# Two heads' attention scores as row tiles of the TensorE array, in the last layer of a four-layer cross-attention stack

## The chip, the cores and the metric

The kernel runs on one core of one Trainium2 chip. The metric is the device time of one launch in microseconds. TensorE (PE) multiplies, VectorE (DVE), ScalarE (ACT) and GpSimd (POOL) do element work, SyncE (SP) starts the transfers.

## The reference

Four attention layers follow each other on a stream `x` of 2 batches x 256 rows x 128 features, with a context of 2 x 512 x 128. Layer 0 has one head and a residual. Layer 1 has 16 heads of self-attention with a linear distance bias, 16 heads of cross-attention and a gated feed-forward, each with a layer norm. Layer 2 has 16 heads of cross-attention between normed inputs and a feed-forward. The last layer is the one that is changed:

```python
qh = (q @ Wq + bq).reshape(B, Lq, H, D)        # H = 16 heads, D = 64
kh = (k @ Wk + bk).reshape(B, Lk, H, D)        # Lq = 256, Lk = 512
vh = (v @ Wv + bv).reshape(B, Lk, H, D)
attn = jnp.einsum('bqhd,bkhd->bhqk', qh, kh) / temperature
attn = jnp.where(mask[:, None, :, :], -jnp.inf, attn)
attn = jax.nn.softmax(attn, axis=-1)
out = jnp.einsum('bhqk,bkhd->bqhd', attn, vh).reshape(B, Lq, H * D)
out = out @ Wfc + bfc
out = out + q                                  # then a layer norm
```

All arithmetic is float32.

## The kernel before

Everything is kept transposed: features on the 128 partitions, rows along the free axis. The attention work of all layers is one list of units. A unit is one head and one block of 128 query rows; there are 64 in the last layer (2 batches, 2 blocks, 16 heads). A tick handles one unit per stage of a pipeline. In tick t, PE issues `scores` of unit t (L488), the four transposes of the probabilities of unit t-2 (`turn`, L496) and, when unit t-4 ends a group, the group's `values_product` (L516) and the transpose of its reciprocals (L523). In the last layer a group is two heads, so the values product comes in odd ticks. DVE takes the masked scores and their maximum (L646), the reciprocals (L664, L666), the copy of every second unit's transposes (L654) and the product that normalises a group (L674), two groups behind. ACT takes the exponential (L804), the other copies (L813) and the copy of the transposed reciprocals (L819).

Buffers set the waits. `ps_s` has two banks: scores of unit n need the maximum of unit n-2 (in the layer before, its exponential). `ps_t` has two banks as well. `ps_o` is one bank, so a values product waits until the last group is normalised (`attn_ready`). All engines work through their own queues in the order of the loop.

Heads of the last layer are 64 wide, so a chunk of 128 partitions of the projected keys (`keys3`, L344) holds two heads. A head is picked out of its chunk on the query side: a copy of the projected queries, multiplied by a column of ones and zeros (`hm64`), has zeros in the partitions of the other head, and the product contracts over all 128 partitions. There is such a copy per head and batch. The projection `q3_proj` (L569) makes four chunks at a time, `q3_bias` (L736) brings them to `q_all`, DVE cuts heads 0 and 1 (`q3_heads`, L732) and GpSimd the other 14 (`cut_head`, L906). Since `q_all` has room for four chunks, the second `q3_bias` waits until GpSimd has cut the first eight heads (`heads_are_cut`).

The values products already use column tiles: the two heads of a group (four of 32 columns in the layers before) go to different columns of the array by `tile_position`, one product after another in the program.

Work between layers (projections, norms, feed-forward) is spread over the ticks of the next batch's units: `GLUE` lists the steps in order, `HOPS` gives each step a distance in ticks from the one before, and `_stretch` widens the distances to fill the 26 ticks there are. For batch 0 the queries of the last layer are made while batch 1 is in the layer before; for batch 1, while batch 0 is in the last layer. `HEADS_READY` and `POOL_HEADS` hold the counts that `scores` waits for.

Of the kernel before, what the change touches and what calls it, by code (L numbers as in the profile page):

```python
# [26 lines left out]
ALU = mybir.AluOpType  # L27
# [3 lines left out]
P = 128  # L31
B, SQ, SK = 2, 256, 512
NQ, NC = B * SQ, B * SK
H = 16
HD = P // H
HW = 64
# [139 lines left out]


def q3(r):
    return [("PE", "q3_proj", r), ("DVE", "q3_bias", r, 0), ("DVE", "q3_bias", r, 1)] + (
        [("DVE", "q3_heads", i) for i in range(2)] if r == 0 else [])  # L180


GLUE = {
# [30 lines left out]
HEADS_READY = {}  # L214
POOL_AT = [[] for _ in range(NT)]
POOL_HEADS = {}
_k = 0
for _s in SLOTS:
    _last = max(t for t, u in enumerate(TICKS) if u and u.slot is _s)
    _steps = GLUE[_s.layer]  # L220
    _from = _last + NORM_LAG + 1
    _times = times(_steps)
    _next = "sx23-"["0sx23".index(_s.layer)]
    _stretch = 1 if _s.layer == "0" else (H * SQ // P - (_from - _last)) / (_times[-1] + 1)
    for _step, _time in zip(_steps, _times):
        if (_s.layer, _s.b) == ("3", B - 1):
            _t = NT - 1 if _step[1:] != ("fc", 0) else _last + PV_LAG
        else:
            _t = _from + int(_time * _stretch)
        GLUE_AT[_t].append((_k, _step, _s.b))  # L230
        _k += 1
        if _step[-1] == 1 and (_step[1] in ("q_heads", "q3_heads") or _step[1:3] == ("q3_bias", 1)):
            if _step[1] != "q3_bias":
                HEADS_READY[_next, _s.b] = _k

            _heads = range(FIRST_HEADS[_next] if _step[1] != "q3_bias" else H // 2, H // 2 if _step[1] == "q3_heads" else H)
            POOL_AT[_t] += [(_k, _s.b, _next, _h) for _h in _heads]
            for _h in _heads:
                POOL_HEADS[_next, _s.b, _h] = len(POOL_HEADS) + 1

# [72 lines left out]
def program(nc, first_w, rest_w, early_w, cols, bv_rows, bv3_row, x_t, ctx_t, dist, mask, out):  # L313
    ctx = ExitStack()
    with ctx:
# [150 lines left out]
        def _(pe):  # L466
            def scores(u):
                s = u.slot
                if u.first and s.layer != "s":
                    pe.wait_ge(prep, PREP_READY[s.layer, s.b])  # L470
                if u.first and s.layer != "0":
                    pe.wait_ge(glue, HEADS_READY[s.layer, s.b])
                if u.qt == 0 and (s.layer, s.b, u.h) in POOL_HEADS:
                    pe.wait_ge(heads_cut, POOL_HEADS[s.layer, s.b, u.h])
                if u.n >= 2:

                    if UNITS[u.n - 2].slot.bias:
                        pe.wait_ge(max_ready, u.n - 1)
                    else:
                        pe.wait_ge(exp_ready, u.n - 1)  # L480
                q = q_heads[:, s.b, u.h, u.qt * P:(u.qt + 1) * P]
                if s.layer == "0":
                    q = q_all[:, s.b, u.qt * P:(u.qt + 1) * P]
                if s.layer in k_stack:
                    q, k = q_split_heads[:, s.b, u.h, u.qt * P:(u.qt + 1) * P], k_stack[s.layer][:, u.h // GH, :]
                else:
                    k = keys3(u.h // 2) if s.layer == "3" else keys[s.layer]
                pe.matmul(ps_s[:, u.n % 2, 0:s.keys], q, k[:, s.b * s.keys:(s.b + 1) * s.keys],  # L488
                          start=True, stop=True).then_inc(scores_ready, 1)

# [117 lines left out]
                if step[0] == "PE":  # L608
                    prep_step(k, step)
            for t in range(NT):  # L610
                if TICKS[t]:
                    scores(TICKS[t])
                u = tick(t - TURN_LAG)
                if u:
                    turn(u)
                u = tick(t - PV_LAG)
                if u and u.n in GROUP_OF_END:
                    values_product(GROUP_OF_END[u.n])
                for k, step, b in GLUE_AT[t]:
                    if step[0] == "PE":  # L620
                        glue_step(k, step, b)
                for k, step in PREP_AT[t]:
                    if step[0] == "PE":
                        prep_step(k, step)

        @block.vector
        def _(dve):
# [49 lines left out]
            def glue_step(k, step, b):  # L677
# [13 lines left out]
                elif name == "q_scale":  # L691
                    heads_are_cut(dve, k)
                    for g in (2 * args[1], 2 * args[1] + 1):
                        part = ps_g[:, g // 2, g % 2 * SQ:(g % 2 + 1) * SQ]
                        if args[0]:
                            ins = dve.tensor_scalar(q_all[:, g, :], part, col(args[0], g), float(HD) ** -0.5, ALU.add, ALU.mult)
                        else:
                            ins = dve.tensor_scalar(q_all[:, g, :], part, float(HD) ** -0.5, None, ALU.mult)
                elif name == "q_split":

                    at = slice(args[0] * 2 * SQ, (args[0] + 1) * 2 * SQ)
                    ins = dve.tensor_tensor(q_flat[:, at].bitcast(F32R), q_flat[:, at], q_lo.bitcast(F32), ALU.subtract)
                elif name == "out_residual":
                    ins = dve.scalar_tensor_tensor(x[:, of(b)], ga[:, 0:SQ], col(args[0]), x[:, of(b)], ALU.add, ALU.add)
                elif name == "scale":
                    ins = dve.scalar_tensor_tensor(stream[args[1]][:, of(b)], ga[:, 0:SQ], col(args[0]), rstd[:, :],
                                                   ALU.mult, ALU.mult)
                elif name == "shift":
                    ins = dve.tensor_scalar(stream[args[1]][:, of(b)], stream[args[1]][:, of(b)], col(args[0]), None, ALU.add)
                elif name in ("ffn_bias", "mlp_bias"):  # L710
                    heads_are_cut(dve, k)
                    for i in range(2):
                        c = 2 * args[0] + i
                        ins = dve.tensor_scalar(hidden[:, c * SQ:(c + 1) * SQ], ga[:, i * SQ:(i + 1) * SQ],
                                                col("b12" if name == "ffn_bias" else "b1", c), None, ALU.add)
                elif name == "ffn_gate":
                    for i in range(2):
                        at = slice(i * SQ, (i + 1) * SQ)
                        ins = dve.scalar_tensor_tensor(scratch[:, at], gb[:, at], col("b12", CH + 2 * args[0] + i),
                                                       scratch[:, at], ALU.add, ALU.mult)  # L720
                elif name == "q_heads":
                    n = FIRST_HEADS["s" if args[0] == "hm8s" else "x"] // 2
                    for h in range(args[1] * n, (args[1] + 1) * n):
                        if args[0] == "hm32":
                            ins = dve.tensor_scalar(q_split_heads[:, b, h, :], q_all[:, h // GH, :].bitcast(F32R),  # L725
                                                    col("hm32", h % GH), None, ALU.mult)
                        else:
                            ins = dve.tensor_scalar(q_heads[:, b, h, :], q_all[:, 0, :], col(args[0], h), None, ALU.mult)  # L728
                elif name == "q3_heads":
                    n = FIRST_HEADS["3"] // 2  # L730
                    for h in range(args[0] * n, (args[0] + 1) * n):
                        ins = dve.tensor_scalar(q_heads[:, b, h, :], q_all[:, h // 2, :], col("hm64", h % 2), None, ALU.mult)  # L732
                elif name == "q3_bias":
                    heads_are_cut(dve, k)
                    for i in (2 * args[1], 2 * args[1] + 1):
                        ins = dve.tensor_scalar(q_all[:, i, :], ps_g[:, i // 2, i % 2 * SQ:(i % 2 + 1) * SQ],  # L736
                                                col("bq3", 4 * args[0] + i), -float(P) ** -0.5, ALU.add, ALU.mult)
                ins.then_inc(glue, 1)

# [155 lines left out]
        def _(pool):  # L895
# [5 lines left out]
            def cut_head(k, b, layer, h):  # L901
                pool.wait_ge(glue, k)
                if layer == "s":
                    ins = pool.tensor_scalar(q_heads[:, b, h, :], q_all[:, 0, :], col("hm8s", h), None, ALU.mult)
                elif layer == "3":
                    ins = pool.tensor_scalar(q_heads[:, b, h, :], q_all[:, h // 2 % 4, :], col("hm64", h % 2), None, ALU.mult)  # L906
                else:
                    ins = pool.tensor_scalar(q_split_heads[:, b, h, :], q_all[:, h // GH, :].bitcast(F32R),  # L908
                                             col("hm32", h % GH), None, ALU.mult)
# [84 lines left out]
```

## Time and profile before

| what | value |
|---|---|
| times of three runs | 504.17, 502.65, 502.25 us (median 502.65) |
| span of the profiled execution | 502.0 us |
| PE, DVE, ACT, POOL busy | 458.2, 347.1, 314.0, 103.1 us |
| mean granted TensorE clock | 0.990 of 2.4 GHz |

The span reaches from the first to the last instruction of one execution taken by the profiler; a run's time also has what lies around it. PE's busy time is that of matmuls, whose ends are modelled, and they overlap one another; PEld is the loading of weights. A float32 product shows as two instructions.

### The profile page before, as it was taken

To read this page: it belongs to the slowest core of one execution; us is meant where nothing else is said; L and a number is where in the kernel's file an instruction comes from. 1 tells how busy PE (TensorE), PEld (TensorE's weight loads), DVE (VectorE), ACT (ScalarE), POOL (GpSimd) and SP (SyncE) were. 2 spreads that over 40 slices of the span, in tenths; PEclk is the share of its full clock that TensorE was granted. 3 is DMA by queue.
4 is the path that set the end of the run, shared out by engine and by line. 5 is a ranking of instruction groups with operands and counts; after the bars stand their busy time and mean duration, and the time that the engine had idled before them with its cause. 6 is when DMAs were issued, how large, how long until landed. Compare 5 with 4: busy or idle time off the path is not lost.

```text
span 502.0 us, 10710 instructions
## 1 busy us (share of the span) xinstructions
PE 458.2 (91%) x3650; PEld 313.4 (62%) x3650; DVE 347.1 (69%) x966; ACT 314.0 (63%) x839; POOL 103.1 (21%) x114
## 2 busy tenths in 40 slices
PE   1869899989998998898988989998999999999995
PEld 0446566755765766675766756575666666666663
DVE  0276786869888967687666998888666577466671
ACT  1224777768877777787777776855566445466661
POOL 0105500005400631107211063207201045000000
PEclk9998999999999999998999999999999999999998
DMA  8800000000000000000000000000000000000000
GB/s 276 364 0 2 2 1 2 1 2 1 3 1 1 4 0 1 2 2 1 1 1 1 2 2 1 2 0 2 2 1 1 2 1 1 1 1 2 1 12 10
DMA packets 2293, 8.98 MB, mean 18 GB/s; under 512 B 320, under 2 KB 1472, under 8 KB 1984
## 3 DMA queue, kind: packets, MB, share of 16 engines
q1 hardware_dynamic: 2240, 8.30, 4.5%
q8 instruction: 30, 0.49, 0.4%
q14 instruction: 23, 0.19, 0.1%
HBM read 8.04 MB, written 0.26 MB: 17 GB/s over the span
## 4 chain that ended last, share of the span: by engine, by line
PE 68%; DVE 11%; issue 9%; ACT 7%; POOL 2%; DMA 1%; SPq 0%; DVEq 0%; ACTq 0%
PE ps_s L488 20%; PE ps_t L496 14%; PE ps_o L516 12%; DVE neg_max L634 4%; PE ps_o L523 3%; ACT probs L804 2%; PE ps_g L549 2%; PE ps_p L592 2%; PE ps_p L602 2%; ACT probs_t L813 2%; PE ps_g L553 1%; PE ps_g L561 1%; PE ps_g L569 1%; PE ps_g L542 1%; DMA vals<-bv_rows 1%
## 5 line engine op out<-in xcount | busy, mean ns | idle before, releaser
L496 PEld LDWEIGHTS ps_t<-w_sb,probs 128*128 128x128 f32 x912 | 112.5, 141 | 72.9 <-issue 46.8
L496 PE MATMUL ps_t<-w_sb,probs 128*128 128x128 f32 x912 | 144.0, 275 | 5.3 <-ACT probs_t L813 2.8
L804 ACT ACTIVATE probs<-biased,neg_max 128x256 f32<-128x256 f32 (+1 forms) x128 | 78.6, 614 | 82.7 <-DVE neg_max L646 81.9
L804 ACT ACTIVATE probs<-ps_s,neg_max 128x512 f32<-128x512 f32 x132 | 91.0, 689 | 61.4 <-DVE neg_max L634 60.4
L634 DVE TENSOR_REDUCE neg_max<-ps_s 128x1 f32<-128x512 f32 x132 | 88.8, 682 | 38.9 <-PE ps_s L488 38.9
L908 POOL TENSOR_SCALAR q_split_heads<-q_all,col_sb 128x256 fp32r<-128x256 f32 x56 | 51.0, 931 | 148.0 <-DVE q_split_heads L725 148.0
L654 DVE COPY probs_t<-ps_t 128x512 f32<-128x512 f32 (+1 forms) x130 | 80.1, 616 | 0.6 <-PE ps_t L496 0.2
L646 DVE CUSTOM_DVE_ANT_0 biased<-ps_s,neg_mask 128x512 f32<-128x512 f32 x64 | 44.2, 690 | 41.6 <-PE ps_s L488 41.4
L813 ACT COPY probs_t<-ps_t 128x512 f32<-128x512 f32 (+1 forms) x130 | 67.4, 518 | 4.7 <-PE ps_t L496 4.7
L516 PE MATMUL ps_o<-probs_t,vals 128*8 128x128 f32 (+2 forms) x1312 | 67.8, 280 | 1.0 <-DVE attn_high L674 0.8
L516 PEld LDWEIGHTS ps_o<-probs_t,vals 128*8 128x8 f32 (+2 forms) x1312 | 50.1, 112 | 13.9 <-issue 12.3
L488 PE MATMUL ps_s<-vals,q_heads 128*128 128x256 f32 x128 | 39.4, 392 | 5.5 <-DVE q_heads L728 4.3
L488 PE MATMUL ps_s<-k,q_split_heads 128*128 128x512 f32 x64 | 37.3, 583 | 4.4 <-ACT probs L804 4.1
L488 PE MATMUL ps_s<-k_x,q_split_heads 128*128 128x512 f32 x64 | 35.4, 552 | 4.9 <-ACT probs L804 4.6
L646 DVE CUSTOM_DVE_ANT_0 biased<-ps_s,vals 128x256 f32<-128x256 f32 x64 | 26.5, 419 | 15.6 <-PE ps_s L488 15.3
L906 POOL TENSOR_SCALAR q_heads<-q_all,col_sb 128x256 f32<-128x256 f32 x28 | 25.3, 923 | 37.7 <-DVE q_heads L732 30.5
L488 PE MATMUL ps_s<-keys_low,q_heads 128*128 128x512 f32 x64 | 32.7, 593 | 0.0
L488 PE MATMUL ps_s<-keys_high,q_heads 128*128 128x512 f32 x64 | 32.7, 593 | 0.0
L488 PEld LDWEIGHTS ps_s<-vals,q_heads 128*128 128x128 f32 x128 | 21.7, 199 | 12.5 <-DVE q_heads L728 4.5
L899 POOL TENSOR_TENSOR q_all<-q_all,scratch 128x512 f32<-128x512 f32 x8 | 10.2, 1270 | 92.8 <-ACT scratch L837 49.4
L819 ACT COPY recip_t<-ps_o 128x128 f32<-128x128 f32 x84 | 22.0, 261 | 8.8 <-PE ps_o L523 8.8
L523 PE MATMUL ps_o<-w_sb,recip 128*128 128x128 f32 x84 | 27.4, 326 | 0.0
(120 smaller groups left out, 597.4 us busy)
## 6 DMA issues: line engine op xcount, KB each, us to landing
w_sb<-rest_w SPq DMA_DIRECT2D x1, 4096.0 KB, 18.2
vals<-early_w SPq DMA_DIRECT2D x1, 1344.0 KB, 8.6
ctx_sb<-ctx_t SPq DMA_DIRECT2D x1, 512.0 KB, 4.3
bv_sb<-bv_row SPq DMA_DIRECT2D x1, 512.0 KB, 18.5
w_sb<-first_w SPq DMA_DIRECT2D x1, 384.0 KB, 3.1
x<-x_t SPq DMA_DIRECT2D x1, 256.0 KB, 3.3
vals<-dist SPq DMA_DIRECT2D x1, 256.0 KB, 9.9
attn<-mask SPq DMA_DIRECT2D x1, 256.0 KB, 10.2
```

What stands on the lines that cost most here:

```text
L488: pe.matmul(ps_s[:, u.n % 2, 0:s.keys], q, k[:, s.b * s.keys:(s.b + 1) * s.keys], start=True, stop=True).then_inc(scores_ready, 1)
L496: mm = pe.transpose(ps_t[:, u.n % 2, c * P:(c + 1) * P], probs[:, u.n % 3, c * P:(c + 1) * P], w("ident"))
L516: pe.matmul(o[i * s.rows:i * s.rows + s.width, 0:P], v[:, s.b * s.chunks + c, at:at + s.width], probs_t[:, (n0 + i) % RING, c * P:(c + 1) ...
L523: pe.transpose(o[:, P:2 * P], recip[:, g % 2, :], w("ident")).then_inc(pv_ready, 1)
L634: dve.tensor_reduce(neg_max[:, u.n % 8:u.n % 8 + 1], ps_s[:, u.n % 2, 0:s.keys], AX.X, ALU.max, negate=True).then_inc(max_ready, 1)
L646: dve.tensor_tensor_reduce(biased[:, u.n % 2, 0:s.keys], ps_s[:, u.n % 2, 0:s.keys], bias, factor, 3.0e38, ALU.add, ALU.min, neg_max[:, u. ...
L654: dve.tensor_copy(probs_t[:, u.n % RING, 0:n], ps_t[:, u.n % 2, 0:n]).then_inc(copied["DVE"], 1)
L804: act.activation(probs[:, u.n % 3, 0:s.keys], src, ACT.Exp, bias=neg_max[:, u.n % 8:u.n % 8 + 1], scale=-1.0 if s.bias else 1.0, accum_out ...
L813: act.copy(probs_t[:, u.n % RING, 0:n], ps_t[:, u.n % 2, 0:n]).then_inc(copied["ACT"], 1)
L819: act.copy(recip_t[:, g % 2, :], ps_o[:, 0, P:2 * P]).then_inc(recip_t_ready, 1)
L906: ins = pool.tensor_scalar(q_heads[:, b, h, :], q_all[:, h // 2 % 4, :], col("hm64", h % 2), None, ALU.mult)
L908: ins = pool.tensor_scalar(q_split_heads[:, b, h, :], q_all[:, h // GH, :].bitcast(F32R), col("hm32", h % GH), None, ALU.mult)
```

## The change

In the last layer the projected queries of a chunk are used as they are. A head contracts over its own 64 partitions, as a row tile of the array, and the two heads of a chunk are issued one behind the other in the even tick, ahead of the transposes. The masked copies on DVE and GpSimd go; `q3_bias` writes all eight chunks of a batch into `q_heads`, and `scores` waits for the first four chunks at a batch's first unit and for the other four at head 8.

```diff
--- before.py
+++ after.py
@@ -176,8 +176,7 @@
 
 
 def q3(r):
-    return [("PE", "q3_proj", r), ("DVE", "q3_bias", r, 0), ("DVE", "q3_bias", r, 1)] + (
-        [("DVE", "q3_heads", i) for i in range(2)] if r == 0 else [])
+    return [("PE", "q3_proj", r), ("DVE", "q3_bias", r, 0), ("DVE", "q3_bias", r, 1)]
 
 
 GLUE = {
@@ -214,6 +213,7 @@
 HEADS_READY = {}
 POOL_AT = [[] for _ in range(NT)]
 POOL_HEADS = {}
+SECOND_HEADS_READY = {}
 _k = 0
 for _s in SLOTS:
     _last = max(t for t, u in enumerate(TICKS) if u and u.slot is _s)
@@ -229,11 +229,14 @@
             _t = _from + int(_time * _stretch)
         GLUE_AT[_t].append((_k, _step, _s.b))
         _k += 1
-        if _step[-1] == 1 and (_step[1] in ("q_heads", "q3_heads") or _step[1:3] == ("q3_bias", 1)):
-            if _step[1] != "q3_bias":
-                HEADS_READY[_next, _s.b] = _k
-
-            _heads = range(FIRST_HEADS[_next] if _step[1] != "q3_bias" else H // 2, H // 2 if _step[1] == "q3_heads" else H)
+        if _step[1:] == ("q3_bias", 0, 1):
+            HEADS_READY[_next, _s.b] = _k
+        if _step[1:] == ("q3_bias", 1, 1):
+            SECOND_HEADS_READY[_s.b] = _k
+        if _step[-1] == 1 and _step[1] == "q_heads":
+            HEADS_READY[_next, _s.b] = _k
+
+            _heads = range(FIRST_HEADS[_next], H)
             POOL_AT[_t] += [(_k, _s.b, _next, _h) for _h in _heads]
             for _h in _heads:
                 POOL_HEADS[_next, _s.b, _h] = len(POOL_HEADS) + 1
@@ -472,19 +475,27 @@
                     pe.wait_ge(glue, HEADS_READY[s.layer, s.b])
                 if u.qt == 0 and (s.layer, s.b, u.h) in POOL_HEADS:
                     pe.wait_ge(heads_cut, POOL_HEADS[s.layer, s.b, u.h])
+                if s.layer == "3" and u.qt == 0 and u.h == H // 2:
+                    pe.wait_ge(glue, SECOND_HEADS_READY[s.b])
                 if u.n >= 2:
 
                     if UNITS[u.n - 2].slot.bias:
                         pe.wait_ge(max_ready, u.n - 1)
                     else:
                         pe.wait_ge(exp_ready, u.n - 1)
+                if s.layer == "3":
+                    rows = slice(u.h % 2 * HW, (u.h % 2 + 1) * HW)
+                    pe.matmul(ps_s[:, u.n % 2, 0:s.keys], q_heads[rows, s.b, u.h // 2, u.qt * P:(u.qt + 1) * P],
+                              keys3(u.h // 2)[rows, s.b * s.keys:(s.b + 1) * s.keys], start=True, stop=True,
+                              tile_position=(u.h % 2 * HW, 0)).then_inc(scores_ready, 1)
+                    return
                 q = q_heads[:, s.b, u.h, u.qt * P:(u.qt + 1) * P]
                 if s.layer == "0":
                     q = q_all[:, s.b, u.qt * P:(u.qt + 1) * P]
                 if s.layer in k_stack:
                     q, k = q_split_heads[:, s.b, u.h, u.qt * P:(u.qt + 1) * P], k_stack[s.layer][:, u.h // GH, :]
                 else:
-                    k = keys3(u.h // 2) if s.layer == "3" else keys[s.layer]
+                    k = keys[s.layer]
                 pe.matmul(ps_s[:, u.n % 2, 0:s.keys], q, k[:, s.b * s.keys:(s.b + 1) * s.keys],
                           start=True, stop=True).then_inc(scores_ready, 1)
 
@@ -608,8 +619,13 @@
                 if step[0] == "PE":
                     prep_step(k, step)
             for t in range(NT):
-                if TICKS[t]:
-                    scores(TICKS[t])
+                u = TICKS[t]
+                if u and u.slot.layer == "3":
+                    if u.h % 2 == 0:
+                        scores(u)
+                        scores(TICKS[t + 1])
+                elif u:
+                    scores(u)
                 u = tick(t - TURN_LAG)
                 if u:
                     turn(u)
@@ -726,14 +742,9 @@
                                                     col("hm32", h % GH), None, ALU.mult)
                         else:
                             ins = dve.tensor_scalar(q_heads[:, b, h, :], q_all[:, 0, :], col(args[0], h), None, ALU.mult)
-                elif name == "q3_heads":
-                    n = FIRST_HEADS["3"] // 2
-                    for h in range(args[0] * n, (args[0] + 1) * n):
-                        ins = dve.tensor_scalar(q_heads[:, b, h, :], q_all[:, h // 2, :], col("hm64", h % 2), None, ALU.mult)
                 elif name == "q3_bias":
-                    heads_are_cut(dve, k)
                     for i in (2 * args[1], 2 * args[1] + 1):
-                        ins = dve.tensor_scalar(q_all[:, i, :], ps_g[:, i // 2, i % 2 * SQ:(i % 2 + 1) * SQ],
+                        ins = dve.tensor_scalar(q_heads[:, b, 4 * args[0] + i, :], ps_g[:, i // 2, i % 2 * SQ:(i % 2 + 1) * SQ],
                                                 col("bq3", 4 * args[0] + i), -float(P) ** -0.5, ALU.add, ALU.mult)
                 ins.then_inc(glue, 1)
 
@@ -902,8 +913,6 @@
                 pool.wait_ge(glue, k)
                 if layer == "s":
                     ins = pool.tensor_scalar(q_heads[:, b, h, :], q_all[:, 0, :], col("hm8s", h), None, ALU.mult)
-                elif layer == "3":
-                    ins = pool.tensor_scalar(q_heads[:, b, h, :], q_all[:, h // 2 % 4, :], col("hm64", h % 2), None, ALU.mult)
                 else:
                     ins = pool.tensor_scalar(q_split_heads[:, b, h, :], q_all[:, h // GH, :].bitcast(F32R),
                                              col("hm32", h % GH), None, ALU.mult)
```

## Rows read from the trace of the kernel before

**Rows 1.** The page's busy time, share of the span and instructions by engine.

```profile
PE 458.2 (91%) x3650; PEld 313.4 (62%) x3650; DVE 347.1 (69%) x966; ACT 314.0 (63%) x839; POOL 103.1 (21%) x114
```

**Rows 2.** Busy time by stage: stretch, its length, each engine, granted clock, DMA.

```profile
300.00:351.24 51.24, 47.76 (x432) 33.59 (x431) 42.67 (x89) 32.30 (x85) 16.80 (x19) 1.00 0.00 1
351.24:420.78 69.54, 69.54 (x505) 46.50 (x505) 45.86 (x143) 40.34 (x103) 16.85 (x19) 1.00 0.01 2
420.78:483.45 62.67, 62.61 (x455) 40.84 (x455) 38.48 (x123) 36.27 (x93) 2.14 (x3) 1.00 0.01 3
```

**Rows 3.** Chain of waits in the last layer: start, length, link.

```profile
440.08 0.86 PE ps_s L488 x2
441.38 0.86 PE ps_s L488 x2
442.67 1.02 PE ps_o L516 x16
```

**Rows 4.** Timeline of one pair: start, time, engine, line, work, [idle before].

```profile
439.91 1.02 PE L488 MATMUL ps_s<-keys_high,q_heads 128*128 128x512 f32 x2
...
440.77 0.60 PE L496 MATMUL ps_t<-w_sb,probs 128*128 128x128 f32 x4
...
440.98 0.69 DVE L646 CUSTOM_DVE_ANT_0 biased<-ps_s,neg_mask 128x512 f32<-128x512 f32 x1 [0.55 <-PE ps_s L488]
...
441.21 1.02 PE L488 MATMUL ps_s<-keys_high,q_heads 128*128 128x512 f32 x2
...
441.59 0.28 DVE L674 TENSOR_TENSOR attn<-ps_o,recip_t 128x128 f32<-128x128 f32 x1
...
441.71 0.72 ACT L804 ACTIVATE probs<-biased,neg_max 128x512 f32<-128x512 f32 x1 [1.33 <-DVE neg_max L646]
442.07 0.60 PE L496 MATMUL ps_t<-w_sb,probs 128*128 128x128 f32 x4
...
442.27 0.69 DVE L646 CUSTOM_DVE_ANT_0 biased<-ps_s,neg_mask 128x512 f32<-128x512 f32 x1 [0.40 <-PE ps_s L488]
...
442.43 0.56 ACT L813 COPY probs_t<-ps_t 128x512 f32<-128x512 f32 x1
442.60 0.85 PEld L516 LDWEIGHTS ps_o<-probs_t,vals 128*64 128x64 f32 x16 [0.17 <-issue]
442.60 1.09 PE L516 MATMUL ps_o<-probs_t,vals 128*64 128x128 f32 x16
...
442.89 0.16 DVE L664 RECIPROCAL recip_small<-row_sum 128x2 f32<-128x2 f32 x1
...
443.23 0.68 DVE L654 COPY probs_t<-ps_t 128x512 f32<-128x512 f32 x1
...
443.63 0.33 PE L523 MATMUL ps_o<-w_sb,recip 128*128 128x128 f32 x1
...
443.79 1.02 PE L488 MATMUL ps_s<-keys_high,q_heads 128*128 128x512 f32 x2
443.99 0.27 ACT L819 COPY recip_t<-ps_o 128x128 f32<-128x128 f32 x1 [0.17 <-PE ps_o L523]
```

**Rows 5.** Timeline of PE, window 442.58 to 442.64 alone.

```profile
442.40 0.27 PE L496 MATMUL ps_t<-w_sb,probs 128*128 128x128 f32 x1
442.60 0.33 PE L516 MATMUL ps_o<-probs_t,vals 128*64 128x128 f32 x2
```

**Rows 6.** Timeline of PE, a values product of the layer before.

```profile
342.20 1.06 PE L516 MATMUL ps_o<-probs_t,v 128*8 128x128 f32 x32
```

**Rows 7.** Timeline at the end of the last layer.

```profile
489.98 0.29 DVE L674 TENSOR_TENSOR attn_high<-ps_o,recip_t 128x128 f32<-128x128 f32 x1 [0.84 <-ACT recip_t L819]
490.42 1.09 PE L516 MATMUL ps_o<-probs_t,vals 128*64 128x128 f32 x16 [0.77 <-DVE attn_high L674]
```

**Rows 8.** Groups from 351.24 to 502: count, busy, mean ns, idle before.

```profile
L906 POOL TENSOR_SCALAR q_heads<-q_all,col_sb 128x256 f32<-128x256 f32 x19 | 17.2, 923 | 20.9 <-DVE q_heads L732 16.7 <-DVE q_all L736 4.2
...
L736 DVE TENSOR_SCALAR q_all<-ps_g,col_sb 128x256 f32<-128x256 f32 x8 | 3.5, 477 | 3.1 <-PE ps_g L569 3.1
L732 DVE TENSOR_SCALAR q_heads<-q_all,col_sb 128x256 f32<-128x256 f32 x2 | 0.7, 348 | 0.0
```

**Rows 9.** Timeline where the last layer starts.

```profile
351.06 0.70 ACT L804 ACTIVATE probs<-ps_s,neg_max 128x512 f32<-128x512 f32 x1
...
351.24 1.02 PE L488 MATMUL ps_s<-keys_low,q_heads 128*128 128x512 f32 x2
```

## The prediction

> **What bounds the kernel now.** I read the views in this order: the busy table for the whole run, the stage table for the last layer, one pair of heads on the timeline, then the places where the pattern starts and ends. The busy table only says that TensorE (PE) leads [rows 1]. The stage table says more: from 351.24 us, where the first product of the last layer starts, to 483.45, where its last pair of heads starts, PE is busy for all but 0.06 us, while VectorE (DVE) and ScalarE (ACT) are busy about 60% [rows 2]. So in these 132.2 us whatever shortens PE's queue shortens the kernel, until some chain through the other engines becomes as long. The chain of waits agrees: there it steps from PE to PE, two score products and one values product for a pair [rows 3].
>
> One pair of heads is the unit to count in. It runs from the score product at 439.91 to the next one at 443.79, 3.88 us [rows 4]. PE does: scores n (the transposes start 0.86 later), four transposes (0.44), scores n+1 (0.86), four transposes (0.53), the values product V (1.03), the transpose of the reciprocals R (0.16). A score product is two instructions of 0.59, the second 0.43 after the first (1.02 less 0.59), so each holds the array for 0.43.
>
> **Whether tiles of the array run side by side.** No row here is of a row tile. The nearest are the values products, which use column tiles. 512 columns hold the array 0.43, so 128 hold it 0.107, and V's 16 instructions one behind the other would take 1.72. They take 1.09 [rows 4], and two of them have started within the first 0.04 us [rows 5]. With four column tiles, 32 instructions take 1.06 where one behind the other they would take 3.4 [rows 6]. So two column tiles run at twice the pace, though each product's two instructions stand together in the program and the next tile's stand behind them. I take the same for row tiles: the pair of score products then takes 0.86 plus a hundredth, not 1.72.
>
> The Trainium skill speaks against this in TensorE: Matmul & The Clock Gate (Part 3, "What overlaps and what doesn't"): matmuls start and end strictly in program order. By that rule the second head could only run beside the second instruction of the first, and a pair would take three slots; [rows 5, 6] don't bear it out for column tiles. The same part gives 3.07 times for four row tiles, which speaks for the overlap.
>
> **What the change adds on PE.** A different tiling costs something at its edges, and V shows how much. The last transpose ahead of V starts at 442.07 + 0.60 - 0.27 = 442.40 and holds the array until 442.51; V begins at 442.60: 0.09 lost. V's last instruction starts at 443.42 and holds it until 443.53; R begins at 443.63: 0.10 lost. And the first instruction behind such an edge is recorded 0.05 to 0.06 longer than its neighbours (0.33 against 0.27), as its weights are loaded in the open [rows 4, 5]. The new order is scores, scores, T, T, V, R, so R now stands between two changes and the transposes behind one. R to scores, 0.16 now, gains 0.09 and an open load; the scores' weight has 128 plain columns, so I bound that load by 0.06 from R's and by twice that. Scores to T gains 0.09 + 0.055. Together 0.30 to 0.35; I take 0.33. Below, it is nothing if row tiles make no edge, which [rows 4] give no ground for, as both edges of V cost. PE alone would then need 3.88 - 0.86 + 0.33 = 3.35 us a pair.
>
> **What is late next.** DVE works in a fixed order: maximum n, normalise (for the group two before the one about to start), maximum n+1, reciprocals, copy. V must not start before the last group was normalised, since both use the one bank ps_o. From the scores' start: the maximum begins 1.07 later (439.91 to 440.98), normalise 1.68 later (441.59) and ends at 1.96 [rows 4]. Today V begins 2.69 after the scores, so this wait is free. At the tail V does wait for it, and begins at 490.42, 0.15 behind normalise's end at 490.27 [rows 7]. In the new order PE would be ready for V at 0.86 + 0.15 + 0.44 + 0.53 = 1.98 or a little less; normalise allows 2.11. From there V takes 1.03 to R, R to the next scores 0.16 + 0.18. The loop is 2.11 + 1.03 + 0.34 = **3.48 us**, longer than PE's own 3.35, so it sets the pair: 0.40 saved, not 0.86.
>
> The other waits have room. Scores n+1 now stand ahead of the transposes and wait for maximum n-1. Maximum n+1 starts at 1.96, ends at 2.65, is seen at 2.80; its waiter is due at 3.48. Behind that wait PE's transposes are queued, and ACT's copies behind those, so only a delay over 0.7 shows. DVE needs 0.61 + 0.28 + 0.62 + 0.34 + 0.68 = 2.5 of 3.48 from the starts in [rows 4], ACT two exponentials, a copy and a small copy, 0.72 x 2 + 0.56 + 0.27 = 2.3. Neither fills the period.
>
> **The rest of the change.** The masked copies: 19 of GpSimd (17.2 us) and two of DVE (0.7) fall in the stage, beside the same work for batch 0 a layer earlier [rows 8]. GpSimd's are hidden: PE has no idle left there for them to cause [rows 2]. DVE's are hidden in the last layer by its idle 40%; in the layer before, where DVE is busy 83%, the two for batch 0 are worth between 0 and 0.7; I take 0.3. q3_bias keeps its eight instructions per batch and only writes elsewhere; its wait for GpSimd's copies goes, and no DVE row idles for GpSimd [rows 8]. With two steps fewer, the planner stretches the rest, 26 ticks over 17 hops rather than 18: no step is dropped or added on PE.
>
> No transfer moves: the only DMA in the stage's code is the store, and no queue is passed.
>
> **The sum.** 32 pairs have 31 distances between them.
> - The first saves nothing. Scores 1 of batch 0 must now wait for the exponential of the layer's last head, which starts at 351.06 and takes 0.70; with 0.15 that is 351.91, so the second product starts 0.67 after the first at 351.24 [rows 9] and the overlap is nearly lost: scores end at 352.77, edge 0.15, eight transposes 0.9, next scores about 353.8, as now.
> - 30 distances at 0.40: 12.0. About nine of them carry a projection on PE too; where it lies between scores and V (five), normalise is early enough and PE's 0.53 counts: 0.13 x 5 = 0.65.
> - DVE's projection biases in an odd tick (two of 0.48, [rows 8]) push maximum n+1 past its 0.7 of room by about 0.2, in some three pairs: -0.6.
> - The tail, whose last transposes wait for an exponential: 0.3. The layer before: 0.3.
>
> 12.0 + 0.65 - 0.6 + 0.6 = 12.65. The profiled span is 502.0; the median of the runs is 502.65, so 0.65 lies around the span or between executions, and I carry it over: **490.0 us**.
>
> **Rivals.**
> - *The loop is looser than I make it*: the edges cost only the 0.09 (scores' load hidden), or V's wait is seen faster than 0.15. Then about 0.55 a pair: 30 x 0.55 + 0.3 = 16.8, 486 us. For it: 0.15 was read on an idle PE [rows 7]. Against: both edges of V show an open load. 0.13.
> - *Program order holds for row tiles*: a pair takes three slots, 1.29. PE: 3.88 - 0.43 + 0.33 = 3.78, saving 0.10; 30 x 0.10 with the 0.3 of the small terms: about 499.5 us. Against it [rows 5, 6], for columns only. The Trainium skill's rule named above is this case. 0.15.
> - *Row tiles do not overlap at all*, the other side: two heads read 64 partitions each but write all 128 partitions of two banks, which no row here does at once. Each product keeps its 0.86 (half the rows are no shorter: 0.43 is set by the 512 columns) and the edges are pure cost: 31 x 0.33 = 10.2 less 0.3: 512.5 us. It decides from the point where the overlap gives less than 0.33 of 0.86, 38%. 0.13.
> - *PE's clock falls to the lower level*, as TensorE now has half-filled products and a wait of 0.13 a pair. The stage runs at 1.00 [rows 2]. A level lower for a tenth of the stage would add some 6 us to my 490, which is still faster; for most of it, well over 502. 0.04 for the latter.
>
> **How the numbers follow.** My forecast has 0.55, alone 486 to 494 (period 3.35 to 3.60). The range must take in the looser loop and the program-order case: 483 to 501. What a measurement of this kernel can tell from no change is about 0.5%, 2.5 us. Faster: 0.55 + 0.13 + half of 0.15 = 0.76. Same: the other half, 0.08. Slower: 0.13 + 0.04, less rounding, 0.16.
>
> **What the profile after would show.** The two score products of a pair start within 0.05 us of each other and the transposes start about 1.0 after them, not 1.86: overlap. Three starts 0.43 apart: program order. V marked as waiting for normalise in most pairs, and distances of 3.48 between plain pairs: the loop. First scores recorded longer, and R to scores at 0.34: the edges. No GpSimd row in the last layer but the two products of the feed-forward. I am wrong if the row tiles don't overlap, if an edge of a row tile costs much more than one of V's, or if scores n+1 is marked as waiting for the maximum in plain pairs.

## The result, and the profile after

| | median of the runs | span of the profiled execution |
|---|---|---|
| before | 503.41 us (502.25 to 504.42, 4 runs) | 502.0 us |
| after | 489.32 us (488.82 to 491.12, 4 runs) | 486.9 us |

The ratio is 0.9728 (95% interval 0.9701 to 0.9756): 14.1 us less. The forecast was 490.0 in 483 to 501. The profiled execution after took 489.04 us, 2.14 more than its span.

Where the 15.1 us between the two spans lie can be read from three points on each timeline: the first score product of the last layer, the first product of its last pair, and the end.

| | before | after | less |
|---|---|---|---|
| up to the first score product | 351.24 | 348.56 | 2.68 |
| from there to the last pair (31 distances) | 132.21 | 120.11 | 12.10 |
| from the last pair to the end | 18.55 | 18.23 | 0.32 |

The page's busy times and the stages after (columns as in [rows 1] and [rows 2], which they answer to):

```profile
PE 441.7 (91%) x3650; PEld 302.1 (62%) x3650; DVE 343.4 (71%) x962; ACT 308.9 (63%) x839; POOL 77.9 (16%) x86
```

```profile
300.00:348.56 48.56, 45.35 (x423) 32.70 (x421) 40.56 (x86) 31.43 (x81) 6.14 (x6) 1.00 0.01 1
348.56:415.00 66.44, 65.84 (x532) 42.95 (x531) 46.58 (x149) 40.03 (x108) 2.56 (x2) 1.00 0.01 1
415.00:468.67 53.67, 52.88 (x429) 33.94 (x427) 35.05 (x116) 31.45 (x88) 0.00 (x0) 1.00 0.01 4
```

PE has as many matmuls as before and still looks full. Its busy time is 16.5 us less; instructions that run side by side count once in it. It now has 0.8 us of gaps in the second half of the last layer, where [rows 2] had 0.06. In the last layer GpSimd is left with two products of the feed-forward.

One pair without other work, after; it answers to [rows 4]:

```profile
464.77 0.72 ACT L815 ACTIVATE probs<-biased,neg_max 128x512 f32<-128x512 f32 x1
...
464.92 0.33 PE L534 MATMUL ps_o<-w_sb,recip 128*128 128x128 f32 x1
465.18 1.13 PE L488 MATMUL ps_s<-keys_high,q_heads 64*128 64x512 f32 x4
...
465.48 0.25 ACT L830 COPY recip_t<-ps_o 128x128 f32<-128x128 f32 x1
466.24 1.09 PE L507 MATMUL ps_t<-w_sb,probs 128*128 128x128 f32 x8
466.34 0.69 DVE L662 CUSTOM_DVE_ANT_0 biased<-ps_s,neg_mask 128x512 f32<-128x512 f32 x1 [0.79 <-PE ps_s L488]
...
466.96 0.28 DVE L690 TENSOR_TENSOR attn<-ps_o,recip_t 128x128 f32<-128x128 f32 x1
...
467.16 0.68 DVE L662 CUSTOM_DVE_ANT_0 biased<-ps_s,neg_mask 128x512 f32<-128x512 f32 x1
467.39 1.09 PE L527 MATMUL ps_o<-probs_t,vals 128*64 128x128 f32 x16
...
468.42 0.33 PE L534 MATMUL ps_o<-w_sb,recip 128*128 128x128 f32 x1
468.67 0.70 PE L488 MATMUL ps_s<-keys_high,q_heads 64*128 64x512 f32 x2
```

The reader should see four things. The four instructions of two score products take 1.13, where the two of one product took 1.02. The transposes follow the scores by 1.06. V begins at 467.39, 0.15 behind the end of normalise (466.96 + 0.28 = 467.24); the last transpose starts at 466.24 + 1.09 - 0.27 = 467.06, so with its slot of 0.11 and an edge of 0.09 PE was ready at 467.26. And the distance to the next pair is 468.67 - 465.18 = 3.49.

A window of 0.05 us on PE shows the overlap itself: the first instruction of each head has started in it, recorded longer than the second (0.69 against 0.59): the weight loads of the pair start at this same moment, in the open.

```profile
465.18 0.70 PE L488 MATMUL ps_s<-keys_high,q_heads 64*128 64x512 f32 x2
```

The first pair of the layer (compare [rows 9]), where the second product waits for an exponential:

```profile
348.29 0.70 ACT L815 ACTIVATE probs<-ps_s,neg_max 128x512 f32<-128x512 f32 x1
...
348.56 1.70 PE L488 MATMUL ps_s<-keys_low,q_heads 64*128 64x512 f32 x4
350.19 1.09 PE L507 MATMUL ps_t<-w_sb,probs 128*128 128x128 f32 x8
351.21 1.19 PE L488 MATMUL ps_s<-keys_low,q_heads 64*128 64x512 f32 x4
```

Four instructions in 1.70, not 1.13: little overlap, and the next pair comes 2.65 later, as before (2.60).

### The profile page after: what moved, and what is told of

The parts are those of the page before. It is cut to its first block, busy times and chain, and to the rows that moved or that the text cites. A ratio compares the mean times of both kernels' runs of the same rounds, so it can differ in the third digit from the quotient of the medians.

```text
span 486.9 us, 10644 instructions
## 1 busy us (share of the span) xinstructions
PE 441.7 (91%) x3650; PEld 302.1 (62%) x3650; DVE 343.4 (71%) x962; ACT 308.9 (63%) x839; POOL 77.9 (16%) x86
## 4 chain that ended last, share of the span: by engine, by line
PE 68%; DVE 11%; issue 9%; ACT 8%; DMA 1%; POOL 1%; SPq 0%; DVEq 0%; ACTq 0%
PE ps_t L507 16%; PE ps_o L527 13%; PE ps_s L499 9%; PE ps_s L488 7%; DVE neg_max L650 4%; PE ps_o L534 3%; ACT probs L815 3%; PE ps_g L560 2%; PE ps_p L603 2%; ACT probs_t L824 2%; PE ps_p L613 2%; PE ps_g L564 2%; PE ps_g L572 1%; PE ps_g L553 1%; PE ps_g L580 1%
## 5 line engine op out<-in xcount | busy, mean ns | idle before, releaser
L507 PEld LDWEIGHTS ps_t<-w_sb,probs 128*128 128x128 f32 x912 | 107.8, 141 | 62.2 <-ACT probs L815 28.5
L507 PE MATMUL ps_t<-w_sb,probs 128*128 128x128 f32 x912 | 140.6, 276 | 4.5 <-ACT probs_t L824 2.8
L662 DVE CUSTOM_DVE_ANT_0 biased<-ps_s,vals 128x256 f32<-128x256 f32 x64 | 26.6, 420 | 16.9 <-PE ps_s L499 16.5
L815 ACT ACTIVATION_READ_ACCUMULATOR probs<-ps_s,neg_max 128x1 f32 x132 | 26.1, 198 | 0.0
L815 ACT ACTIVATION_READ_ACCUMULATOR probs<-biased,neg_max 128x1 f32 x128 | 24.0, 188 | 0.0
L499 PEld LDWEIGHTS ps_s<-k,q_split_heads 128*128 128x128 f32 x64 | 12.5, 195 | 16.1 <-ACT probs L815 9.5
```

The source lines that it names most:

```text
L507: mm = pe.transpose(ps_t[:, u.n % 2, c * P:(c + 1) * P], probs[:, u.n % 3, c * P:(c + 1) * P], w("ident"))
L662: dve.tensor_tensor_reduce(biased[:, u.n % 2, 0:s.keys], ps_s[:, u.n % 2, 0:s.keys], bias, factor, 3.0e38, ALU.add, ALU.min, neg_max[:, u. ...
L815: act.activation(probs[:, u.n % 3, 0:s.keys], src, ACT.Exp, bias=neg_max[:, u.n % 8:u.n % 8 + 1], scale=-1.0 if s.bias else 1.0, accum_out ...
```

## The experiments

My theory was the one of the prediction: row tiles overlap; their edges cost PE about a third of a microsecond a pair; the loop over normalise sets 3.49 where PE alone needs 3.36; the copies are worth next to nothing. The rivals: the saving comes from the copies, from the issue order, or PE's own work is what sets 3.49.

**The copies alone.** Neither row tiles nor paired issue.

```diff
-                    rows = slice(u.h % 2 * HW, (u.h % 2 + 1) * HW)
-                    pe.matmul(ps_s[:, u.n % 2, 0:s.keys], q_heads[rows, s.b, u.h // 2, u.qt * P:(u.qt + 1) * P],
-                              keys3(u.h // 2)[rows, s.b * s.keys:(s.b + 1) * s.keys], start=True, stop=True,
-                              tile_position=(u.h % 2 * HW, 0)).then_inc(scores_ready, 1)
+                    pe.matmul(ps_s[:, u.n % 2, 0:s.keys], q_heads[:, s.b, u.h // 2, u.qt * P:(u.qt + 1) * P],
+                              keys3(u.h // 2)[:, s.b * s.keys:(s.b + 1) * s.keys], start=True, stop=True).then_inc(scores_ready, 1)
...
-                u = TICKS[t]
-                if u and u.slot.layer == "3":
-                    if u.h % 2 == 0:
-                        scores(u)
-                        scores(TICKS[t + 1])
-                elif u:
-                    scores(u)
+                if TICKS[t]:
+                    scores(TICKS[t])
```

> The changed kernel with neither row tiles nor paired issue: a score product contracts over all 128 partitions, in its own tick, as before, and no masked copy exists. It leaves out the picking of a head from its chunk (both heads' scores are added). My theory: the copies cost next to nothing, so pairs keep their distance of 3.88 us and the time is that of before less the gain of the layer ahead, 0 to 1 us: about 502.6 against 503.4. Rival (the copies were what the change saved): near 489.

502.56 us, ratio 0.9999 (0.9974 to 1.0024). A plain pair on PE:

```profile
469.42 1.02 PE L487 MATMUL ps_s<-keys_low,q_heads 128*128 128x512 f32 x2
...
473.29 1.02 PE L487 MATMUL ps_s<-keys_high,q_heads 128*128 128x512 f32 x2
```

3.87 us, as before. So GpSimd's copies were hidden, as [rows 2] had said: PE had no gap for them. They are not the 12 us.

**The issue order alone.** The first half of the diff above, with the paired issue kept.

> The changed kernel with the two heads of a chunk issued together, but each contracting over all 128 partitions, with no row tile. It leaves out the picking of a head from its chunk. My theory: without overlap and without the edges of a row tile PE needs what it needed before, 3.88 us a pair, so the time is about 502.5, the 12 us of the last layer gone. Rival (the gain comes from the issue order, which keeps PE fed): near 489 to 495.

502.62 us, ratio 0.9995 (0.9968 to 1.0022). The pair:

```profile
467.66 1.45 PE L487 MATMUL ps_s<-keys_low,q_heads 128*128 128x512 f32 x3
468.95 1.04 PE L505 MATMUL ps_t<-w_sb,probs 128*128 128x128 f32 x8
...
471.11 1.88 PE L487 MATMUL ps_s<-keys_high,q_heads 128*128 128x512 f32 x4
```

(The first row's window cuts its first instruction off.) Four whole-height instructions take 1.88: three slots of 0.43 and the last one's 0.59, strictly one behind the other, against 1.13 for the four of row tiles. Issuing two heads together gives nothing without the tiles.

**Row tiles without a partner.** The second half of the diff alone.

> The changed kernel with row tiles, but each head issued in its own tick, with its transposes behind it: row tiles that have no partner. My theory: each product keeps its 0.43 x 2 and pays two edges of its own, about 0.33 each head, 0.67 a pair over the 3.88 of before: 4.55 us a pair, 31 x 0.67 = 20.8 us over the 502.6 without copies: about 523. Rival (half the rows make a product shorter, or the edges are free): 503 or less.

523.25 us, ratio 1.0407 (1.0374 to 1.0441); 523 was expected. The pair:

```profile
488.13 1.12 PE L488 MATMUL ps_s<-keys_high,q_heads 64*128 64x512 f32 x2
489.18 0.66 PE L507 MATMUL ps_t<-w_sb,probs 128*128 128x128 f32 x4
489.77 1.12 PE L488 MATMUL ps_s<-keys_high,q_heads 64*128 64x512 f32 x2
490.82 0.66 PE L507 MATMUL ps_t<-w_sb,probs 128*128 128x128 f32 x4
491.41 1.09 PE L527 MATMUL ps_o<-probs_t,vals 128*64 128x128 f32 x16
492.43 0.33 PE L534 MATMUL ps_o<-w_sb,recip 128*128 128x128 f32 x1
492.69 1.12 PE L488 MATMUL ps_s<-keys_high,q_heads 64*128 64x512 f32 x2
```

4.56 us. A product over 64 partitions is no shorter than one over 128, and each pays its edges: scores to transposes 1.05, not 0.86; the transposes' four take 0.66, not 0.60. This is the same kernel as the changed one but for the order of issue, and 34 us apart from it. It puts a price on both halves: edges of 0.34 for each lone tile, and an overlap that has to pay for them.

**The loop over normalise, two ways.** First a second bank: odd groups use the bank of the projections, which are over by then.

```diff
+        def out_bank(g):
+            s = UNITS[GROUP_END[g]].slot
+            return ps_p if s.layer == "3" and g % 2 else ps_o
...
+                spare = 1 if g and out_bank(g) is not out_bank(g - 1) else 0
                 if g >= 1:
-                    pe.wait_ge(attn_ready, g)
-                o = ps_o[:, 0, :]
+                    pe.wait_ge(attn_ready, g - spare)
+                o = out_bank(g)[:, 0, :]
```

The reads of this bank by VectorE and ScalarE change to `out_bank(g)` as well.

> The changed kernel with a second bank for the values products of the last layer (the bank of the finished projections), so that a values product no longer waits for the normalising of the group just before it. My theory: that wait sets the pair at 3.49 us, with PE itself at 3.36, so a pair without a projection between scores and values gains 0.13, some 27 pairs: 3.4 us, about 486 against 489.3. Rival (PE alone, or the wait for the exponential that the trace names ahead of the transposes, sets the pair): no change, 489.

486.96 us, ratio 0.9672 (0.9637 to 0.9707). A plain pair:

```profile
461.71 1.13 PE L492 MATMUL ps_s<-keys_high,q_heads 64*128 64x512 f32 x4
462.77 1.09 PE L511 MATMUL ps_t<-w_sb,probs 128*128 128x128 f32 x8
463.79 1.09 PE L532 MATMUL ps_p<-probs_t,vals 128*64 128x128 f32 x16
464.82 0.33 PE L539 MATMUL ps_p<-w_sb,recip 128*128 128x128 f32 x1
465.08 1.13 PE L492 MATMUL ps_s<-keys_high,q_heads 64*128 64x512 f32 x4
```

3.37 us: V follows the transposes by 1.02, where it was 1.15. The whole stretch of 31 distances, taken between the first maxima of the first and the last pair, is 117.6 against 120.1, 2.5 less; I had expected 3.4. 21 of the 31 distances shortened by 0.12, those with other work mostly by nothing. In two of these, which follow biases of a projection on VectorE, the second head's product now starts 0.14 behind the first, as it waits for a maximum. The whole time alone would not settle it, since its interval (0.9637 to 0.9707) overlaps those of the changed kernel (0.9701 to 0.9756, and 0.9676 to 0.9734 in the repeat below); the pair in the trace does.

Then the same wait shortened by order alone, beside a repeat of the changed kernel and the next experiment on one chip.

```diff
+                early = tick(t - NORM_LAG)
+                early = early if early and early.n in GROUP_OF_END and early.slot.layer == "3" else None
+                if early:
+                    normalise(GROUP_OF_END[early.n])
                 if TICKS[t]:
                     maximum(TICKS[t])
...
-                if u and u.n in GROUP_OF_END:
+                if u and u.n in GROUP_OF_END and not early:
                     normalise(GROUP_OF_END[u.n])
```

> The changed kernel once more, beside the next two on one chip. Both theories: 489 us, a pair without other work 3.49 us; executions differ by 1 to 2 us where TensorE's clock drops for some 3.4 us in the middle of the kernel or not.

> The changed kernel with one bank for the values products as it has, but in the last layer VectorE normalises a group ahead of the maximum of the even tick, not behind it. My theory: the copy of the reciprocals is there 0.55 us after the scores start and the maximum can begin 1.16 after, so normalising fits ahead of it, the values product is free early, and a pair comes to PE's own 3.36 us as with two banks: about 486. Rival (normalising now waits for the copy of the reciprocals and pushes the maxima back): 489 or more.

The changed kernel: 488.84 us, ratio 0.9705 (0.9676 to 0.9734). Normalise first: 486.64, ratio 0.9655 (0.9634 to 0.9676). Its timeline:

```profile
449.65 1.13 PE L488 MATMUL ps_s<-keys_low,q_heads 64*128 64x512 f32 x4
449.75 0.27 ACT L834 COPY recip_t<-ps_o 128x128 f32<-128x128 f32 x1
450.05 0.29 DVE L690 TENSOR_TENSOR attn_high<-ps_o,recip_t 128x128 f32<-128x128 f32 x1 [0.80 <-ACT recip_t L834]
...
450.81 0.69 DVE L662 CUSTOM_DVE_ANT_0 biased<-ps_s,neg_mask 128x512 f32<-128x512 f32 x1 [0.46 <-PE ps_s L488]
...
451.73 1.09 PE L527 MATMUL ps_o<-probs_t,vals 128*64 128x128 f32 x16
...
453.01 1.13 PE L488 MATMUL ps_s<-keys_low,q_heads 64*128 64x512 f32 x4
```

Normalise ends 0.47 before the maximum can begin, and the pair is 3.36. A bank more and no bank more come to the same between the first and the last pair: there it was this wait, nothing else of the second bank. Only behind the last pair does the second bank give something more: from there to the end it is 18.2 us in the changed kernel and with normalise first, and 17.4 with two banks.

**One edge less.** On top of the two banks, the transpose of the reciprocals moves behind the next pair of scores, so that V's column tiles are followed by row tiles at once.

```diff
+                if not (s.layer == "3" and tick(last.n_tick + PV_LAG + 1)):
+                    turn_recip(g)
+
+            def turn_recip(g):
                 pe.wait_ge(recip_ready, g + 1)
-                pe.transpose(o[:, P:2 * P], recip[:, g % 2, :], w("ident")).then_inc(pv_ready, 1)
+                pe.transpose(out_bank(g)[:, 0, P:2 * P], recip[:, g % 2, :], w("ident")).then_inc(pv_ready, 1)
...
                         scores(TICKS[t + 1])
+                        last = tick(t - PV_LAG - 1)
+                        if last.slot.layer == "3":
+                            turn_recip(GROUP_OF_END[last.n])
```

> Two banks for the values products, and in the last layer the transpose of the reciprocals moves from behind the values product to behind the next pair of scores, so that PE goes from column tiles straight to row tiles: three edges a pair, not four. My theory: an edge costs 0.09 and an open load of 0.055, so a pair comes from 3.37 to 3.22 us, 30 x 0.15 = 4.5: about 482.3 us. Rival (the later transpose holds up ScalarE's copy and VectorE's normalising, or a change between two tilings costs more than one from the whole array): 486 or more.

484.72 us, ratio 0.9633 (0.9591 to 0.9675), the fastest here, 4.1 below the changed kernel on the same chip; 482.3 was expected. The interval overlaps that of normalise first (0.9634 to 0.9676), so the step from there is read from the trace.

```profile
457.86 1.13 PE L495 MATMUL ps_s<-keys_high,q_heads 64*128 64x512 f32 x4
458.92 0.33 PE L545 MATMUL ps_o<-w_sb,recip 128*128 128x128 f32 x1
459.08 1.04 PE L514 MATMUL ps_t<-w_sb,probs 128*128 128x128 f32 x8
460.05 1.09 PE L535 MATMUL ps_p<-probs_t,vals 128*64 128x128 f32 x16
461.07 1.13 PE L495 MATMUL ps_s<-keys_high,q_heads 64*128 64x512 f32 x4
```

A plain pair is 3.21 us, as expected from an edge of 0.09 + 0.055. The stretch shrank by 2.6 to 115.1, not by 4.5: pairs that carry other work got less, and some became longer. In four of them the second head's product waits for a maximum, which costs 0.19 or 0.29. One of the longer two:

```profile
397.63 0.87 DVE L761 TENSOR_SCALAR q_heads<-ps_g,col_sb 128x256 f32<-128x256 f32 x2
...
398.41 0.68 DVE L676 CUSTOM_DVE_ANT_0 biased<-ps_s,neg_mask 128x512 f32<-128x512 f32 x1
...
398.87 1.42 PE L495 MATMUL ps_s<-keys_high,q_heads 64*128 64x512 f32 x4
```

The two biases of a projection hold the maximum back until 399.09 (398.41 + 0.68), and the pair of score products takes 1.42, not 1.13.

A change from column to row tiles costs what one from the whole array costs: V's last instruction starts at 460.87, holds its slot until 460.97, and scores begin at 461.07.

| kernel | a plain pair, us | first maxima of the first to the last pair, us |
|---|---|---|
| before, copies gone, order alone | 3.88 | 132.2 |
| row tiles without a partner | 4.56 | 153.4 |
| changed | 3.49 | 120.1 |
| two banks | 3.37 | 117.6 |
| normalise first | 3.37 | 117.4 |
| reciprocals behind scores | 3.22 | 115.1 |

## Why the prediction came out as it did

**The last layer: the mechanism right, the size in part by luck.** 12.05 was forecast for the 31 distances, 12.10 came, but three of its terms were off and cancelled. The plain pair saved 0.39, not 0.40, so 30 of them give 11.6, not 12.0. Four pairs, not five, gained 0.51, which is 0.5, not 0.65. And the term of -0.6, DVE's biases that push a maximum "past its 0.7 of room by about 0.2, in some three pairs", did not come: in the two pairs where the push is largest the score products take 1.14, not 1.13. The push is real, and the room was just enough for it; the wait shows only when the loop is shorter, as in the two-banks run and the last one.

Overlap of row tiles, inferred from column tiles, holds: the first starts lie within one window of 0.05 us, and the four instructions take 0.75 less than with the full height (1.88 to 1.13). PE's own need was put at 3.35 and is 3.37 once the loop is open; the loop was put at 3.48 and is 3.49. The edge between R and scores: 0.26 from R's start and 0.10 of open load, 0.36, where 0.34 was taken and the bound was 0.37. The first pair gained nothing (2.60 before, 2.65 after), and the end behind the last pair gained 0.32 for 0.3, as said. A pair with a projection between scores and V gained more than a plain one (4.74 to 4.23, 0.51, against 0.39).

**Program order: refuted for row tiles.** That rival would have put the second head's first instruction 0.43 behind the first head's. Both start within 0.05 us, and the second instruction of the first head starts 0.53 after them. The rival took its rule from the Trainium skill, TensorE: Matmul & The Clock Gate (Part 3, "What overlaps and what doesn't"), by which matmuls start and end strictly in program order. If the two instructions of a product stand one behind the other in that order, the trace disagrees with the rule here, and the measurement decides. The kernel has one matmul per product, though; if the two are passes of that one matmul, the heads did start in order, and no run here tells these apart.

**No overlap: refuted, but the price of the edges was real.** Row tiles without a partner cost 20 us over before. The forecast's turning point, an overlap worth 0.33 a pair, is the same number seen from the other side.

**The looser loop, and the clock: neither came.** The looser loop would have shown plain pairs of 3.33; V followed normalise by 0.15, as taken, and they are 3.49. The granted clock was 1.00 through the last layer's 31 distances, as before.

**The layer before: mis-sized.** The step that missed is "DVE's ... are worth between 0 and 0.7; I take 0.3". From the first maximum of that layer's batch 1 to its last, before took 54.77 us; the changed kernel took 53.86 and the kernel without copies 53.85. So 0.9, outside my bounds. The kernel without copies also has the spread-out steps and lacks the wait for GpSimd, so the run shows that 0.9 goes with the copies, not which of the three it is. The trace of before speaks against the wait: the copies that VectorE's bias needs end at 339.37 + 5.42 = 344.79, and the bias, at 345.29, had waited for PE's projection.

```profile
339.37 5.42 POOL L906 TENSOR_SCALAR q_heads<-q_all,col_sb 128x256 f32<-128x256 f32 x6 [13.78 <-DVE q_heads L732]
...
345.29 0.88 DVE L736 TENSOR_SCALAR q_all<-ps_g,col_sb 128x256 f32<-128x256 f32 x2 [1.48 <-PE ps_g L569]
```

The copies' own 0.73 is the largest part that can be named. How the 0.9 is split between the copies and the spread-out steps stays open.

**What lies around the span: mis-set.** I carried 0.65 over from the median of three runs, but the profiled execution need not be the median one. After, 2.14 lie around the span. In the runs made beside the experiments it was 1.8 for before and 2.1 to 2.3 for every variant, so 0.65 was far too little for either kernel. With the median of all four runs of before, 503.41, the same sum would have given 490.8; 489.3 came. Of the 1.4 between them 0.6 is the layer before; the rest is no larger than what the runs of one kernel differ by. That 490.0 came so close is therefore luck in part: a base 0.8 too low and a saving 1.4 too small made up for each other.

**What was not the change's.** Of the 2.68 us ahead of the last layer 0.9 is the above, 0.4 is there from the first 60 us of the run on, and 1.5 comes at 228 us, where before lost PE's clock for a while and after did not. Stages before (first two rows) and after (the same work):

```profile
224.50:228.50 4.00, 2.85 (x14) 1.51 (x12) 3.93 (x10) 3.73 (x9) 0.00 (x0) 1.00 0.01 2
228.50:232.50 4.00, 3.70 (x39) 2.41 (x40) 2.52 (x5) 2.18 (x7) 3.26 (x4) 0.57 0.00 0
```

```profile
224.20:228.20 4.00, 2.82 (x14) 1.48 (x12) 3.93 (x10) 3.73 (x9) 0.00 (x0) 1.00 0.01 2
228.20:232.20 4.00, 3.73 (x48) 2.82 (x49) 3.57 (x8) 2.85 (x9) 3.29 (x4) 1.00 0.00 0
```

Ahead of it PE was busy 2.85 of 4 us in the one and 2.82 in the other, so this does not set the kernels apart. Of the seven other profiled executions, two had such a stretch at the same place. The 15.1 of the two spans therefore overstate the change: 12.1 + 0.9 + 0.3 = 13.3 is what can be put down to it, inside the interval of the runs (0.9701 to 0.9756 of 503.41, 12.3 to 15.1) and at the lower edge of the repeat's (0.9676 to 0.9734 of 504.03, 13.4 to 16.3). How often the other runs of either kernel had such a stretch is not known, so up to some 2 us between the kernels' medians stay without a cause.

**What the profile was to show.** Overlap, 3.49 and GpSimd's rows came as named. V, forecast to be marked as waiting for normalise, was not. The trace has instead, for the stage after (engine, line, whom it waited for, total, times, longest):

```profile
PEld ps_t L507 <- ACT probs L815: 16.8, 23, 0.8
PEld ps_o L527 <- issue: 7.4, 30, 0.3
```

The second row is that wait, put down to "issue": 0.27 in each plain pair, of which the edge is the larger part. The first looks like a much larger wait for an exponential, 0.76 in each pair, and was the rival of the two-banks run. It is none: in the pair above that exponential ends at 464.77 + 0.72 = 465.49, 0.75 ahead of the transposes at 466.24, and until then the score products hold the array. With the second bank the pair became 3.37, and the transposes still stood 1.06 behind the scores. Idle time on PE's weight loads need not be idle time of PE.

## What to carry to other kernels

Here two half-height products as row tiles side by side took the array's time of one, and a row tile without a partner was pure cost, 0.34 us each. Before counting the overlap, count the changes of tiling it adds and arrange the products so that there are as few as possible. Then follow the buffers: when PE's queue becomes shorter, a wait that used to have 0.6 us of room (V at 442.60, normalise's end at 441.87 and 0.15 in [rows 4, 7]), here on the one output bank, takes back part of the gain, and moving the instruction that frees it may cost nothing.

## What the runs showed of the hardware

- An edge between two tilings lost 0.09 to 0.10 us in front of the first weight load, between the whole array and column tiles, the whole array and row tiles, and column and row tiles alike. The open load behind it was 0.05 for 64 columns and for a transpose, 0.10 for 128 plain float32 columns.
- A float32 product over 64 partitions held the array as long as one over 128 (0.43 us an instruction at 512 columns).
- Two row tiles writing all 128 partitions of two PSUM banks at once ran without any loss that shows: the second pair of instructions starts 1.13 - 0.59 = 0.54 after the first, 0.43 and the open load of 0.10.
- TensorE's clock fell to the lower of its two levels for some 3.4 us in some executions and not in others, with PE busy 2.8 to 2.9 of the 4 us before it both where it fell and where it did not; one such stretch cost about 1.5 us here.
